# Graph aggregation with gathers: the order of VectorE's work at a step's start, and the engine that makes the features' low part

## The diff under test

VectorE does slot 1's mask (`second_picks`) and the words of the next tile (`top_words`) ahead of `first_chunk`, which stood in front of both. The subtraction that makes the low part (`over`) goes from GpSimd's queue to VectorE's, behind `moments` and ahead of the last chunk. The computation stays the same.

```diff
@@ GpSimd
-            def over(three):
-                j, at = twos(three), three.p
-                pool.wait_ge(part_done, j + 1)
-                pool.sem_inc(begun, 1)
-                pool.tensor_tensor(xp[:, 1 - three.half, at:at + 2, 1, :], x_piece[:], xp[:, 1 - three.half, at:at + 2, 0, :],
-                                   ALU.subtract).then_inc(over_done, 1)
...
-                if three and three.p % 2 == 0 and not (isinstance(three.g, int) and three.g == B - 1):
-                    over(three)
@@ VectorE
+            def over(three):
+                j, at = twos(three), three.p
+                dve.wait_ge(part_done, j + 1)
+                dve.tensor_tensor(xp[:, 1 - three.half, at:at + 2, 1, :], x_piece[:], xp[:, 1 - three.half, at:at + 2, 0, :],
+                                  ALU.subtract).then_inc(over_done, 1)
...
                 if three:
-                    first_chunk(three)
+                    second_picks(three)
                 if two:
                     done(dve, words_sum, two.t)
                     top_words(two, 0)
                     both = top_words(two, 1)
                 if three:
-                    second_picks(three)
+                    first_chunk(three)
                 if two:
                     after(both)
                     dve.sem_inc(words_read, 1)
...
+                if three and three.p % 2 == 0 and not (isinstance(three.g, int) and three.g == B - 1):
+                    over(three)
                 if three:
                     finish(three, halve(three))
```

## What the kernel has to compute

```python
scores = jnp.where(adj != 0, -jnp.arange(N), -jnp.inf)
vals, idx = jax.lax.top_k(scores, 25)
feats = jnp.where((vals > -jnp.inf)[..., None], x[idx], -jnp.inf)
agg = feats.max(axis=2)
agg = jnp.where((degree <= 25)[..., None], jnp.maximum(agg, 0.0), agg)
h = jnp.concatenate([x, agg], axis=-1)
out = jax.nn.relu(h @ W + b)
return layernorm(x + out)
```

## Where the time went without the edit

| | |
|---|---|
| time, median of 3 runs | 2464.09 us (2461.98 to 2464.9) |
| the profiled execution's own time, its span | 2470.3 us, 2468.7 us |
| TensorE (matmul) | 2011.7 us busy, 81% |
| VectorE | 1906.8 us, 77% |
| GpSimd | 1701.6 us, 69% |
| ScalarE | 1521.7 us, 62% |
| TensorE's mean granted clock | 0.914 of full speed |
| chain that ended last, by engine | GpSimd 32%, issue 23%, DMA 21%, VectorE 18%, TensorE 4% |

### Its profile

The page is one execution under the profiler, slowest core; times in us unless marked ns, Lnnn a source line. Parts: engine busy times, 40 slices in busy tenths (PEclk is TensorE's granted clock), DMA queues, the critical chain, the costliest instruction groups (busy, mean ns, idle before and its releaser), DMA issues.

```text
span 2468.7 us, 49499 instructions
## 1 busy us (share of the span) xinstructions
PE 2011.7 (81%) x17928; PEld 1812.1 (73%) x17928; DVE 1906.8 (77%) x4346; ACT 1521.7 (62%) x1810; POOL 1701.6 (69%) x1594
## 2 busy tenths in 40 slices
PE   5788888888888878887888877988888888888862
PEld 4677877777777777776777777877877777777751
DVE  4767767877788877886778877888778887788865
ACT  5566666666666666665666656666666666666620
POOL 6565666777767776776667777677776777667744
PEclk8889999999998999999989999998999999999985
DMA  4233333443433343343344344343343433434322
GB/s 158 92 115 119 109 128 119 122 138 123 139 124 125 120 141 126 121 140 123 112 131 139 118 126 139 119 146 125 120 138 124 137 126 122 146 105 132 104 78 65
DMA packets 146526, 304.44 MB, mean 123 GB/s; under 512 B 41519, under 2 KB 99684, under 8 KB 129015
## 3 DMA queue, kind: packets, MB, share of 16 engines
q1 hardware_dynamic: 73264, 185.23, 21.8%
q0 software_dynamic: 72960, 115.52, 16.7%
HBM read 371.85 MB, written 17.83 MB: 158 GB/s over the span
## 4 chain that ended last, share of the span: by engine, by line
POOL 32%; issue 23%; DMA 21%; DVE 18%; PE 4%; POOLq 2%; ACT 0%; DVEq 0%; SPq 0%; ACTq 0%
POOL rows L397 28%; DMA rows<-in_x_dram,idx 21%; DVE rows L626 4%; DVE ps_pick L613 4%; POOL list_rows L504 3%; DVE most L602 3%; PE ps_pick L1060 1%; POOL xp L387 1%; PE ps_y L1088 1%; DVE most_in L825 1%; DVE idx L827 1%; DVE absent L823 1%; DVE scale L661 1%; DVE n_rest L601 0%; PE ps_y L1106 0%
## 5 line engine op out<-in xcount | busy, mean ns | idle before, releaser
L397 POOL DMA_INDIRECT rows<-in_x_dram,idx x1280 | 1371.4, 1071 | 607.7 <-issue 363.8
L1060 PE MATMUL ps_pick<-xp,pick 128*128 128x256 f32 x8192 | 1086.3, 287 | 56.7 <-DVE rows L626 52.7
L1060 PEld LDWEIGHTS ps_pick<-xp,pick 128*128 128x128 f32 x8192 | 1008.8, 192 | 66.5 <-issue 58.1
L872 ACT CAST mask<-ps_work 128x1024 f16<-128x1024 bf16 x256 | 256.7, 1003 | 350.4 <-PE ps_work L1006 347.7
L894 ACT ACTIVATE rows<-zeros 128x2560 f32<-128x2560 f32 x128 | 299.5, 2340 | 219.1 <-DVE agg L641 218.9
L882 ACT ACTIVATE code<-ps_work 128x512 bf16<-128x512 f32 x512 | 278.5, 594 | 194.3 <-PE ps_work L1020 193.9
L1006 PE MATMUL ps_work<-ident_h,sign_sb 128*128 128x128 bf16 x2048 | 172.1, 233 | 265.0 <-DVEq L802 256.9
L613 DVE TENSOR_TENSOR ps_pick<-ps_pick,rows 128x1024 f32<-128x1024 f32 (+1 forms) x256 | 244.9, 957 | 163.5 <-PE ps_pick L1060 88.0
L620 DVE TENSOR_TENSOR rows<-ps_pick,rows 128x1024 f32<-128x1024 f32 x128 | 156.2, 1220 | 277.2 <-DMA rows<-in_x_dram,idx 269.4
L1006 PEld LDWEIGHTS ps_work<-ident_h,sign_sb 128*128 128x128 bf16 x2048 | 133.4, 104 | 282.8 <-issue 281.4
L1088 PE MATMUL ps_y<-w_sb,hT 128*128 128x256 f32 x1024 | 323.3, 473 | 0.0
(11 more groups left out here) (132 smaller groups left out, 2693.8 us busy)
## 6 DMA issues: line engine op xcount, KB each, us to landing
adj_sb<-in_adj_dram SPq DMA_DIRECT2D x128, 1024.0 KB
rows<-in_x_dram,idx POOLq DMA_INDIRECT x1280, 2.5
x_sb<-in_x_dram SPq DMA_DIRECT2D x128, 128.0 KB
out_dram<-res SPq DMA_DIRECT2D x128, 128.0 KB
x_piece<-in_x_dram SPq DMA_DIRECT2D x56, 256.0 KB
list_rows<-in_x_dram,list_idx POOLq DMA_INDIRECT x200, 2.9
list_rows<-in_x_dram SPq DMA_DIRECT2D x1, 2048.0 KB, 10.5
w_sb<-in_L_gnn_W_dram SPq DMA_DIRECT2D x1, 512.0 KB, 11.3
```

Source lines behind the costliest of these rows:

```text
L397: pool.indirect_dma_start(out=rows[:, b, k, :], out_offset=None, in_=x_rows, in_offset=bass.IndirectOffsetOnAxis(ap=idx[:, b, k:k + 1], ax ...
L872: act.copy(mask[:, 8 * h:8 * h + 8, :], ps_mask[h]).then_inc(mask_done[h], 1)
L1060: last = pe.matmul(ps_pick[c % 2][:, o, :], pick[q][:, k, :], xp[:, three.half, k, part, :], start=(k == blocks[0] and part == 0), stop=(k ...
```

## Forecast, written ahead of the run

The prediction took the loop of VectorE's idx, GpSimd's row gathers and VectorE's waits for rows to bound the kernel; 80 + 26 - 13 = 93 us less gave 2371 us, range 2310 to 2440 us.

## Measured

Change in run time: -6.4%.

The changed kernel takes 2303.26 us (2299.93 to 2308.66, four runs) against 2463.03 us of the kernel before on the same chip (the three runs of the table and one more): a ratio of 0.936, with a 95% interval from 0.9331 to 0.939. The profiled execution took 2302.64 us; its span is 2301.0 us.

A forecast was written before the change was run, and what follows sets the result against it.

The forecast's parts named there:

- the side: Sign for the whole kernel: faster by over 0.2% given 0.87, within 0.2% given 0.05, slower given 0.08.
- The words are also released earlier to TensorE, which costs nothing: VectorE's signal that TensorE may overwrite the words: it comes earlier, at no cost; no gain was counted.
- the 199 us of the forecast: VectorE's wait for the first rows: most that hiding work there can bring, 75 steps x 2.65 us.
- 75 + 48: Steps of 128 where VectorE waits for first rows (75) and, in 48 more, second rows; nearly every step ends so.
- The subtraction's leaving GpSimd: GpSimd's queue: 20 of the 56 subtractions of 1.29 us counted as gain, 26 us.
- the whole 72 us of it: GpSimd's queue: all the subtraction work that leaves it, 56 x 1.29 us.
- The sum of 93 us less: Whole kernel: 80 + 26 - 13 us saved, giving 2371 us.
- the term of the order: VectorE's wait for the first rows: 2.65 us of work per step moved into it, 40 per cent counted, 80 us.
- the 13 us for VectorE: VectorE's queue: the added subtraction, 39 us in all, counted as a third lost, 13 us.
- The way to the slower side: Row waits on VectorE: wait only moves to second rows, all 39 us of subtraction lengthen the loop, 2503 us; slower 0.08.

## Afterwards

### Why the prediction was wrong about the size, and right about the side

The main cause is when TensorE is allowed to overwrite the words. VectorE makes `idx`, the list of rows to gather, from words that TensorE sums, and signals when it has read them; TensorE's next transposes wait for that signal. Before the change VectorE read the words behind its first maximum, which waits for gathered rows. TensorE's transposes therefore began 2.73 us after that maximum had begun (median of the 128 steps), and TensorE waited for the signal for 256.9 us in all. With the words read ahead they begin 0.20 us after it, the wait for the signal is 122.5 us, and VectorE's wait for the third and the last chunk, which TensorE makes behind those transposes, fell from 118.4 to 24.4 us. With the changed order kept and the signal alone put back, to 2.74 us behind in the median (there it waits for the second rows too), the kernel took 2430.9 us instead of 2303.3 us, and VectorE's wait for the chunks rose to 199.2 us. With only the words ahead it took 2311.3 us; with only slot 1's mask ahead, 2418.5 us, no better than the old order with the subtraction on VectorE (2422.7 us). So of the 119 us by which the order shortens that kernel, about 111 us come with the words and their release, and 4 us with the mask; the mask's run is uncertain by some 20 us, so its 4 us can't be told from nothing.

That the signal is the cause is shown by these runs. How TensorE's lateness becomes longer steps is shown in part only: in the chain that ended last TensorE has 4% of the span before, 1% after and 5% with the signal late, but also 1% in the old order with the subtraction on VectorE, which is nearly as slow.

Point by point:

1. "The words are also released earlier to TensorE, which costs nothing" was the step that failed. The forecast put it at nothing without asking what it might bring, and it is the main gain: about 111 of the 119 us. The trace of the kernel before had it: TensorE's longest wait, 256.9 us, was for the signal behind the words, and VectorE waited 88.0 us for the third chunk, which TensorE makes behind those transposes. They had to be read as one loop: words read, transposes, ranks, chunks, the next words.
2. The forecast put the two maxima over words and the mask, 2.65 us a step, into VectorE's wait for the first rows, and counted 40 per cent of the most that this can bring, 80 us. That had the size low and the mechanism wrong. The new order alone brought 128 us against its kernel before (2327.2 against 2455.1 us). The most that hiding the work could bring was a little less than the 199 us of the forecast, 186 us, as a wait shorter than 2.65 us hides only its own length. (The steps with a wait for rows are 120 of 128 and not 75 + 48, as 3 steps have both; the reading that nearly every step has one stands.) The work did move into the wait, and half of that came back as a wait for the second rows, which rose from 75.2 to 164.9 us, as was forecast. But work of nearly the same length, 1.31 us of mask against 1.34 us of words, is worth nothing that can be measured, or nearly all, according to whether the release goes with it.
3. The subtraction's leaving GpSimd was counted as 26 us, which was near: its move brought 24 us on top of the new order (2303.3 against 2327.2 us), and alone 32 us (2422.7 against 2455.1 us). GpSimd still waits 146.2 us for `idx` in the changed kernel, and still 112.0 us with the subtraction kept on it, which fits that not the whole 72 us of it showed.
4. On VectorE the subtraction was to take 0.70 us, and a third of the 39 us to lengthen the kernel, 13 us. The length was about right (0.659 us) and the share wrong: with the subtraction done twice the kernel took 2301.3 us, so the second one costs nothing and only shortens VectorE's waits for rows, by 31 us.
5. The sum of 93 us less was thus short of 160 us for the most part by the term of the order, 80 us instead of some 120 to 130, and by the 13 us for VectorE. The way to the slower side, that the wait for the first rows only moves to the second rows, happened to about half of it, and the kernel was faster all the same. That the side came out right was in good part luck: the same reordering moved the release, which the forecast had put at nothing, along with the work that it counted on.

TensorE's clock added to this. In the kernel before, behind a wait of 6.24 us for the signal, the granted clock of the next 4.5 us was 0.52, the lower level of 1.2 GHz, and the layer's eight matmuls took 3.44 us; behind a wait of 0.25 us one step later it was 1.00, and they took 1.89 us. The windows of these two stretches, whose last columns are the granted clock, the DMA share and GB/s:

```profile
1208.90:1213.40 4.50, 4.49 (x23) 3.73 (x24) 4.33 (x14) 3.07 (x3) 1.59 (x1) 0.52 0.21 58
...
1225.90:1228.30 2.40, 2.36 (x18) 2.09 (x19) 1.05 (x2) 1.84 (x3) 1.61 (x1) 1.00 0.12 26
```

The Trainium skill, "TensorE: Matmul & The Clock Gate", section "What's actually happening", says that TensorE's clock is set by how busy it has lately been; the two windows agree with it, 0.52 after the long wait and 1.00 after the short one. Over the whole run the granted clock rose from 0.914 to 0.964 and TensorE's busy time fell by 85 us. TensorE's idle time fell by 83 us, so on its side half of the shorter span is less time in matmuls. The clock is a part of the mechanism and not all of it: with the signal put late it was 0.947, and TensorE's busy time had already fallen by 56 us against the kernel before, while the kernel took only 24 us less than that (2430.9 against 2455.1 us). How much of the gain the clock holds by itself was not isolated.

### What to carry to other kernels

When an instruction that waits for a transfer stands at the head of an in-order queue, look at which signals stand behind it, not only at which work: here a buffer's release to another engine was worth some 111 us, and mask work of nearly the same length as the words was worth nothing that could be measured, to within some 20 us. Before an early release is called free, find who waits for it, and follow that engine to the place where it is waited for in turn. Work put in front of a wait on an engine that has such waits in most steps can cost nothing, even at 84% busy: 33 us more of it on VectorE changed nothing here.

### What the runs showed of the hardware

A gather's issue on GpSimd takes 1.00 us in the median. One that starts while VectorE makes a 128x2048 mask from bf16 takes longer: the changed kernel has 80 of these, none is under 1.58 us, their mean is 1.70 us, and each ends 0.86 to 0.87 us after the mask does. A gather that is under way when the mask begins may stay at 1.00 us, as the first one here. In the changed kernel, GpSimd's timeline and then VectorE's:

```profile
1231.61 1.00 POOL L389 DMA_INDIRECT rows<-in_x_dram,idx  x1 [0.30 <-issue]
1232.92 1.59 POOL L389 DMA_INDIRECT rows<-in_x_dram,idx  x1 [0.30 <-issue]
1234.81 1.00 POOL L389 DMA_INDIRECT rows<-in_x_dram,idx  x1 [0.30 <-issue]
...
1232.29 1.35 DVE L586 TENSOR_SCALAR pick<-code 128x2048 fp32r<-128x2048 bf16 x1
```

The mean of the 1280 gathers rose with the change from 1071 to 1099 ns, 35 us of GpSimd's queue in all. The new order puts more gathers into a mask, 80 instead of 34 (mean 1.73 us before), and that is 31 of the 35 us. The Trainium skill, "SBUF — State Buffer", section "SBUF: two separate sides" and the box on the trap behind it, says that VectorE in a mode that takes both ports keeps GpSimd from writing descriptors until its instruction ends. The trace agrees in kind: the long gather overlaps the mask's last 0.72 us and takes 0.59 us more, and the constant 0.87 us from the mask's end to the gather's is what a wait for that end would leave. In which mode the mask runs no run here shows, and the link is read from overlap and was not tried by itself.
